# Attention of a small tower: score matmuls on 32-row strips in pairs, value matmuls on 32-column strips, and a new order of every engine's step

## The diff under test

- Scores: queries (`q_t`) and keys (`k_masked`) lie so that a quarter's 4 heads have 32 rows, two heads for each 128-token half (`m`). The mask is now on the keys and has two values (even and odd head), so one VectorE instruction for each sequence takes the place of four. A matmul has 32 rows and 256 moving columns; those of two quarters, on different row strips and in different banks, alternate.
- Values: the values are stationary, padded with zeros to 32 columns for each head, and the turned probabilities move. Two heads add up in one strip of 32 output partitions and four strips are written in turn, so attention comes out already turned. A second set of the same 16 matmuls, with a constant `head_ones`, gives the sums.
- Sums: they are turned back, inverted by VectorE, widened to 256 columns, turned again and multiplied in; the turn of `attn` and its ScalarE copy go.
- Exponentials: for even quarters as before (4 ScalarE instructions); for odd quarters VectorE subtracts the maxima (`differences`), the differences are turned, and ScalarE's move out of PSUM is the exponential.
- ScalarE instead of VectorE now computes `new_base` and `x2`; the copy of the logits is gone, and the routing reads them from PSUM.
- The pipeline is deeper by two stages (`ahead`, `past`, and `halved` for weights), all scores of a sequence belong to one step, every engine's step is in a new order, and the last steps are written out instead of looped.

```diff
...
-                    step(*(sequence(i + d) for d in (2, 1, 0, -1, -2)), unit_of(i, FIRST_I), unit_of(i, FIRST_I + 2))
+                    step(*(sequence(i + d) for d in (3, 2, 1, 0, -1, -2, -3)), *(unit_of(i, FIRST_I + n) for n in (0, 2, 3)))
...
-            straight(LAST_I, LAST_I + 2)
-            loop(LAST_I + 2, SEQS - 2, False)
-            straight(SEQS - 2, SEQS + 2)
+            straight(LAST_I, SEQS + 3)
...
-            def scores(at, q):
-                n = 4 * at.i + q
-                if q == 0:
+            eng.wait_ge(fold_sb, 3)
+            def scores(at, two):
+                if two == 0:
                     eng.wait_ge(k_sb, at.i + 1)
-                eng.wait_ge(q_sb, n + 1)
-                wait(eng, exp_sb, n - 1)
-                s = S[q % 2]
-                eng.matmul(s[:, :], identb[:, :], causal[:, :], start=True, stop=False)
+                wait(eng, exp_sb, 2 * at.i + two)
+                wait(eng, dif_sb, 2 * at.i + two)
+                for q in (2 * two, 2 * two + 1):
+                    eng.matmul(S[q % 2][:, :], identb[:, :], causal[:, :], start=True, stop=False, skip_group_check=True)
+                for m in range(KC):
+                    for q in (2 * two, 2 * two + 1):
+                        group = slice(q * ROWS, (q + 1) * ROWS)
+                        mm = eng.matmul(S[q % 2][:, m * 2 * P:(m + 1) * 2 * P], q_t[group, at.u, m, :],
+                                        k_masked[group, at.u, m * 2 * P:(m + 1) * 2 * P], start=False, stop=(m == KC - 1),
+                                        skip_group_check=True)
+                        if m == KC - 1:
+                            mm.then_inc(s_ps, 1)
+            def probs_turn(at, q):
+                eng.wait_ge(dif_sb if q % 2 else exp_sb, 2 * at.i + q // 2 + 1)
+                wait(eng, pT_sb, 4 * at.i + q - 1)
                 for h in range(QH):
-                    mm = eng.matmul(s[:, h * P:(h + 1) * P], q_masked[:, q * QH + h, :], k_t[:, at.u, q // 2, :],
-                                    start=False, stop=(h == QH - 1))
-                mm.then_inc(s_ps, 1)
-            def probs_turn(at, q):
-                n = 4 * at.i + q
-                eng.wait_ge(exp_sb, n + 1)
-                wait(eng, pT_sb, n - 1)
-                for h in range(QH):
-                    mm = eng.transpose(PT[q % 2][:, h * P:(h + 1) * P], probs[:, q % 2, h * P:(h + 1) * P], ident[:, :])
+                    mm = eng.transpose(PT[q % 2][:, h * P:(h + 1) * P], probs[:, q, h * P:(h + 1) * P], ident[:, :])
                 mm.then_inc(pT_ps, 1)
-            def weigh_values(at, q):
-                n = 4 * at.i + q
-                eng.wait_ge(pT_sb, n + 1)
-                if q == 0:
+            def weigh_values(at, two):
+                eng.wait_ge(pT_sb, 4 * at.i + 2 * two + 2)
+                if two == 0:
                     eng.wait_ge(v_sb, at.i + 1)
-                    wait(eng, attn_sb, at.i)
-                for h in range(QH):
-                    c = (q * QH + h) * VW
-                    mm = eng.matmul(AV[:, c:c + AVN], probs_t[:, q % 2, h * P:(h + 1) * P], v_one[:, at.u, c:c + AVN],
-                                    start=True, stop=True)
+                    wait(eng, av_sb, at.i)
+                for col in (0, D):
+                    for b in range(2):
+                        for j in range(QUARTERS):
+                            h = 8 * two + 2 * j + b
+                            turned = probs_t[:, h // QH, (h % QH) * P:(h % QH + 1) * P]
+                            if col == 0:
+                                mm = eng.matmul(AV[j * ROWS:(j + 1) * ROWS, two * P:(two + 1) * P],
+                                                v_half[:, at.u, h * ROWS:(h + 1) * ROWS], turned, start=(b == 0),
+                                                stop=(b == 1), skip_group_check=True)
+                            else:
+                                mm = eng.matmul(AV[j * ROWS:(j + 1) * ROWS, D + two * P:D + (two + 1) * P],
+                                                head_ones[:, b * ROWS:(b + 1) * ROWS], turned, start=(b == 0),
+                                                stop=(b == 1), skip_group_check=True)
                 mm.then_inc(av_ps, 1)
...
+            def step(ahead, early, front, mid, back, chosen, past, measured, split, halved):
                 if mid is not None:
+                    scores(mid, 0)
                 if back is not None:
+                    weigh_values(back, 1)
+                if chosen is not None:
+                    eng.wait_ge(attn_sb, chosen.i + 1)
+                    wait(eng, c_idx, chosen.i)
                     for c in range(KC):
                         mm = eng.matmul(OB[:, D:2 * D], attn_t[:, c, :], wo_s[:, c, :], start=(c == 0), stop=(c == KC - 1))
                     mm.then_inc(o_ps, 1)
+                if split is not None and split.u == 0:
+                    eng.wait_ge(e_diag, split.k + 1)
+                    eng.wait_ge(v_sb, mid.i + 1)
+                    if front is not None:
+                        eng.wait_ge(f_bn, front.i + 1)
+                    eng.matmul(VB[:, 0:D], onesb[:, :], exponent_diag.rearrange("p a b -> p (a b)"),
+                               start=True, stop=True).then_inc(e_all, 1)
                 if mid is not None:
+                    probs_turn(mid, 0)
+                if front is not None:
+                    eng.wait_ge(z_sb, front.i + 1)
+                    wait(eng, q_sb, front.i)
+                    wait(eng, k_sb, front.i)
+                    eng.transpose(FB[0:ZN, 0:P], z[:, 0:ZN], ident[:, :]).then_inc(zT_ps, 1)
+                if early is not None:
+                    eng.wait_ge(emb_in[early.u], 32 * (early.k + 1))
+                    wait(eng, q_sb, early.i - 1)
+                    wait(eng, k_sb, early.i - 1)
+                    eng.transpose(FB[:, P:2 * P], pair_emb[:, early.u, :], ident[:, :]).then_inc(embT_ps, 1)
+                if mid is not None:
+                    probs_turn(mid, 1)
+                if back is not None:
+                    eng.wait_ge(av_sb, back.i + 1)
+                    wait(eng, hid_sb, back.i)
+                    turn(OB, av_row[:, D:2 * D], sumT_ps)
+                if mid is not None:
+                    scores(mid, 1)
+                if back is not None:
+                    eng.wait_ge(wide_sb, back.i + 1)
+                    turn(OB, wide_rec, norm_ps)
                 if front is not None:
                     eng.wait_ge(yT_sb, front.i + 1)
+                    if early is not None:
+                        eng.wait_ge(embT_sb, early.i + 1)
                     for m in range(4):
                         mm = eng.matmul(FB[:, m * P:(m + 1) * P], zqk_s[:, m * P:(m + 1) * P], y_t[0:ZN, :],
                                         start=True, stop=True)
                     mm.then_inc(qk_ps, 1)
+                if chosen is not None:
+                    eng.wait_ge(x2_sb, chosen.i + 1)
+                    if mid is not None:
+                        eng.wait_ge(pT_sb, 4 * mid.i + 2)
+                    turn(PT[1], x2[:, chosen.u, :], x2T_ps)
                 if mid is not None:
+                    weigh_values(mid, 0)
                 if front is not None:
+                    eng.wait_ge(sum_sb, front.i + 1)
                     wait(eng, v_sb, front.i)
                     if split is not None and split.u == 0:
                         eng.wait_ge(e_max, split.k + 1)
                     eng.matmul(VB[:, 0:D], y_t[0:ZN, :], zv_s[:, :], start=True, stop=True).then_inc(v_ps, 1)
                 if early is not None:
                     eng.wait_ge(embT_sb, early.i + 1)
+                    wait(eng, sum_sb, early.i)
+                    wait(eng, v_sb, early.i - 1)
+                    eng.matmul(VB[:, D:2 * D], emb_t[:, :], proj_s[:, :], start=True, stop=True).then_inc(h_ps, 1)
                 if mid is not None:
+                    probs_turn(mid, 2)
+                if chosen is not None:
+                    eng.wait_ge(x2T_sb, chosen.i + 1)
+                    if back is not None:
+                        eng.wait_ge(attn_sb, back.i + 1)
                     for c in range(KC):
                         mm = eng.matmul(OB[:, D:D + RN], x2_t[:, c, :], rw_s[:, c, :], start=(c == 0), stop=(c == KC - 1))
                     mm.then_inc(lg_ps, 1)
+                if mid is not None:
+                    wait(eng, x2T_sb, mid.i - 1)
+                    probs_turn(mid, 3)
...
             def exps(at, q):
-                n = 4 * at.i + q
-                eng.wait_ge(max_sb, n + 1)
-                wait(eng, pT_ps, n - 1)
+                n = 2 * at.i + q // 2
+                eng.wait_ge(max_even, n + 1)
                 for h in range(QH):
-                    act = eng.activation(probs[:, q % 2, h * P:(h + 1) * P], S[q % 2][:, h * P:(h + 1) * P], ACT.Exp,
-                                         bias=minus_max[:, q % 2, h:h + 1])
```

(130 more changed lines are left out.)

300 lines of the change are left out of this document (95 added, 205 removed).

## The computation

```python
h = 0.5 * (weight[h1(x)] @ proj + weight[h2(x)] @ proj)             # [32, 128, 256]
y = layernorm(layernorm(h)) * ln_w + ln_b
q, k, v = y @ wq, y @ wk, y @ wv                                    # 16 heads of 16
attn = softmax(q @ k.T / 4 + causal) @ v                            # per head, 128 x 128
h = h + (attn @ wo + layernorm(h))
n = layernorm(h)
top_w, top_idx = top_k(softmax(n @ router_w.T), 2)
h = h + sum over the two experts of top_w * (silu(n @ gate.T) * (n @ up.T)) @ down.T
```

## The kernel as it stood

| what | value |
|---|---|
| time, median of 3 runs | 995.5 us (994.82 to 996.13) |
| the profiled execution | 994.79 us, span 992.7 us |
| busy, share of the span | PE 93%, PEld 79%, DVE 62%, ACT 53%, POOL 48% |
| granted TensorE clock, mean | 0.969 of full |
| `hidden` (L1078), once for each sequence | x32, starts from 47.2 to 475.5 us |
| 430 to 444 us, a step without expert weights | PE busy 14.00 of 14.00 us, DVE 10.29, ACT 8.68 |

### One profiled run, no edit

How to read it: one execution, slowest core, us unless ns; L and a number is a source line. 1 busy time by engine, 2 the same in 40 slices (tenths; PEclk the granted TensorE clock), 3 DMA queues, 4 the chain that set the end, 5 groups by cost and what they waited for, 6 DMA issues and landing times. The chain is left out here.

```text
span 992.7 us, 26963 instructions
## 1 busy us (share of the span) xinstructions
PE 923.5 (93%) x7297; PEld 780.2 (79%) x7298; DVE 617.9 (62%) x1665; ACT 524.5 (53%) x1363; POOL 480.6 (48%) x710
## 2 busy tenths in 40 slices
PE   3999999999999999999329999999999999999996
PEld 1899999888888989999216777777777777777774
DVE  2677789999999987776793444444444444444443
ACT  1566667888888888666113333333333333333332
POOL 3333344676676677442343444444444444444442
PEclk9999999999999999999559999999999999999999
DMA  2436631000000000000001222222222222222222
GB/s 62 192 106 206 195 130 29 18 26 27 20 20 27 27 17 25 28 27 23 17 11 28 39 42 42 42 40 39 38 41 42 42 39 41 38 42 42 42 40 25
DMA packets 28955, 49.01 MB, mean 49 GB/s; under 512 B 5136, under 2 KB 23312, under 8 KB 27888
## 3 DMA queue, kind: packets, MB, share of 16 engines
q0 software_dynamic: 15680, 20.80, 13.5%
q1 hardware_dynamic: 13232, 27.68, 8.1%
HBM read 30.60 MB, written 17.86 MB: 49 GB/s over the span
## 5 line engine op out<-in xcount | busy, mean ns | idle before, releaser
L750 PE MATMUL bank<-gu_all,region 128*128 x1704 | 267.6, 314 | 1.1 <-ACT region L914 0.8
L750 PEld LDWEIGHTS bank<-gu_all,region 128*128 128x128 f16 x1704 | 165.4, 98 | 87.5 <-issue 4.7
L549 POOL DMA_INDIRECT out_hidden<-region,row_idx x71 | 113.6, 1601 | 159.0 <-DVE region L1263 158.2
L1242 DVE SCALAR_TENSOR_TENSOR region<-bank,up_gain,region 128x352 f32<-128x352 f32 x142 | 82.8, 584 | 151.4 <-ACT region L924 151.4
L924 ACT ACTIVATE region<-bank,gate_gain 128x352 f32<-128x352 f32 x142 | 78.5, 553 | 181.8 <-PE bank L750 176.5
L771 PE MATMUL bank<-down_all,region 128*128 (+1 forms) x1278 | 151.5, 272 | 1.4 <-DVE region L1250 1.4
L807 ACT ACTIVATE region<-bank,region 128x128 f32<-128x128 f32 x512 | 143.7, 376 | 11.6 <-DVE region L983 9.6
L600 PEld LDWEIGHTS bank<-region 128*128 128x128 f32 x1024 | 135.7, 193 | 7.7
L600 PE MATMUL bank<-region 128*128 128x128 f32 x1024 | 136.1, 276 | 0.0
L621 PEld LDWEIGHTS bank<-region 128*128 128x128 f32 x1024 | 127.8, 192 | 8.5 <-ACT region L839 6.1
L621 PE MATMUL bank<-region 128*128 128x96 f32 x1024 | 133.5, 273 | 0.7 <-ACT region L839 0.7
(11 more groups left out here) (191 smaller groups left out, 1335.5 us busy)
## 6 DMA issues: line engine op xcount, KB each, us to landing
gu_all<-in_gate_up SPq DMA_DIRECT2D x8, 1408.0 KB, 7.1
down_all<-in_down SPq DMA_DIRECT2D x8, 768.0 KB, 9.3
normed_tokens<-x_row SPq DMA_DIRECT2D x32, 129.0 KB, 2.3
out_hidden<-hidden SPq DMA_DIRECT2D x32, 128.0 KB, 2.2
region<-normed_tokens,tok_idx POOLq DMA_INDIRECT x71, 2.9
out_hidden<-region,row_idx POOLq DMA_INDIRECT x71, 3.9
region<-in_emb,gathered_idx POOLq DMA_INDIRECT x64, 2.5
region<-in_wq SPq DMA_DIRECT2D x1, 256.0 KB, 3.0
```

The costliest lines, as they stand in the source:

```text
L549: eng.indirect_dma_start(out=out, out_offset=bass.IndirectOffsetOnAxis(ap=row_idx[:, at.u:at.u + 1], axis=0), in_=y_s[:, at.u, :], in_offs ...
L750: mm = eng.matmul(bank[2 * half + g][:, 0:HALF], xe_t[:, at.u, (x_part * KC + c) * P:(x_part * KC + c + 1) * P], gu_parts[:, e, c, half, w ...
L1242: eng.scalar_tensor_tensor(out=h_s[:, half, :], in0=bank[2 * half + 1][:, 0:HALF], scalar=up_gain[:, bass.ds(at.i, 1)], in1=silu[:, half, ...
```

## Measured

Change in run time: +0.24%.

The changed kernel takes 998.1 us (median of 20 runs, 995.1 to 1003.3 without one disturbed run); the kernel before took 995.6 us (20 runs). The ratio is 1.0024, 95% interval 1.0014 to 1.0034: slower by a quarter of a per cent, where 952 us was forecast. The profiled execution took 1001.4 us, at the long end.

What follows compares the result with a forecast made beforehand. TensorE, busy 96.7 of 100 us, was taken to set the pace over the sequences. Per step 1.8 + 3.5 + 0.2 - 7.0 = -1.5 us, over 31 steps -46 us, plus a few us of filling: 952 us, 80% range 925 to 988.

Steps and rivals of the forecast that it cites:

- Scores 1.8 us if the strips run side by side, values and sums half of the one-by-one cost, 3.5 us: TensorE, each step over the sequences: scores 3.6 to 1.8 us; values and sums 3.5 us, 7.0 one by one.
- The feared case, strips one after another: TensorE's strips don't run side by side: a step gains 3.6 us plus 0.2 for turns, about 1113 us; slower 0.11.
- All of TensorE's gain is therefore on the path: Stage over the sequences: VectorE and ScalarE end near 11 us, below TensorE's 12.3, so its 1.5 us a step counts fully.
- VectorE ends near 11: VectorE's step, from 13.1 us: drops three maskings (2.0 us) and x2 (1.0 us), gains two subtractions (1.4 us).
- New waits may take 0.1 to 0.5 us: Between scores, maxima and exponentials: new waits of 0.1 to 0.5 us, against slack from all four quarters in one step.
- Two more steps of filling cost a few us: Filling and draining of the deeper pipeline: two more steps, partly empty, cost a few us.

Runs made afterwards that it cites:

- the one run that was to remove it: On the changed kernel, VectorE's down-weight measure and exponent instructions moved ahead of the norm statistics of `early`, the clamp left out: 988.5 us, ratio to before 0.9948.

## Afterwards

### Why the prediction was wrong

The main cause of the outcome: TensorE was relieved as forecast, but the gain arrived only in the steps without expert weights (13.4 us down to 11.5), while the steps with expert weights got longer, from 14.5 to about 15.8 us, above all because the new order of the engines' queues put GpSimd's gathers ahead of a result that VectorE waits for, and a store that had become late ahead of the load of the last expert's weights. These 18 steps took 23.2 us more where 27 less were forecast; that is 50 us, and the whole miss is 46. The evidence is two moves of order that take no work away. With GpSimd's embedding gather moved to the end of its step, the kernel took 984.8 us in place of 998.1; with the expert weights' load issued before the late store, 990.1 us. With both, and with VectorE's exponent instructions moved and one of them (a clamp of two columns) left out, it took 973.4 us, a ratio to the kernel before of 0.978.

- "Scores 1.8 us if the strips run side by side, values and sums half of the one-by-one cost, 3.5 us": right in kind. Scores went from 3.6 to 2.1 us a step, close to the 1.8; values and sums from 3.4 to 2.0 us, not 3.5, so that term was too careful. Against that, about 0.6 us a step for changing between full size and strips was not in the sum. TensorE's gain was 1.9 to 2.0 us in a step where it sets the pace, against 1.5 forecast; that it is so near is two errors that partly cancel. The feared case, strips one after another, was far off.
- "All of TensorE's gain is therefore on the path": this is the step that failed. It compared busy times, TensorE's 12.3 us with VectorE's and ScalarE's near 11, and took the largest for the length of the step. The kernel before already spoke against it: steps without expert weights took 13.4 us, a pair of steps with them 29.0 us, 2.2 us more than twice 13.4, though TensorE has only one matmul of 0.11 us more to do there. After the change no engine set the pace of these steps by its busy time: in four of the 18, TensorE was busy for 85%, VectorE 83%, ScalarE 73%, GpSimd 64%. VectorE waited up to 1.69 us for GpSimd's inverse root, which stood behind two gathers; a VectorE instruction of two columns took 1.48 us instead of 0.17, since a 1.5 us subtraction of GpSimd ran; ScalarE then waited 1.88 us for the scale, and TensorE 1.4 to 1.7 us behind both. In the kernel before these two small instructions met no subtraction (0.42 and 0.17 us); the one that did, the scaling of `x` on VectorE, took 0.99 us in place of 0.40.
- "VectorE ends near 11": mis-sized. It was busy for 13.2 us a step, as before. Two instructions that grew by 1.25 and 1.3 us, each in every second step, took back 1.3 us, and 0.3 us is the widening of the sums' reciprocals, which the forecast had left out. In steps without expert weights, where nothing blocks it, VectorE's work fell by 0.8 us, not 2.
- "New waits may take 0.1 to 0.5 us": mis-sized. A step with expert weights lost the 1.9 us that TensorE gained and 1.3 us more, so that the waits there are worth about 3.2 us a step.
- "Two more steps of filling cost a few us": the first sequence ended 11.2 us later in the profiled execution. About 6 us of it look like the deeper pipeline and about 5 us like TensorE's half clock at the start, 24 us long instead of 7: the kernel with the exponent instructions moved, whose half clock there lasted 7 us, ended the first sequence 6.1 us later than the kernel before. And nothing was said of the load order: the deeper pipeline makes the routing weights one step later, a store waits for them, the load of the last expert waits for the store, and VectorE for the load, 6.5 us; the step took 21.9 us, and with the load issued earlier 11.8 us and the whole 8 us less.

TensorE's clock is not the cause. It dipped to its lower level, 1.2 GHz, after TensorE's waits, a mean of 0.89 of full in four such steps. With the exponent instructions moved, it stayed at full, 2.4 GHz, from 143 to 372 us, and a pair of steps still took 30.4 us, against 29.0 before the change; TensorE was busy for 24 us of it. With 16 matmuls a step added to keep TensorE busy the clock was full too and the steps took 15.6 us (999.5 us); but there TensorE had about 15 us of work, so that run alone proves little. In the changed kernel the dips lengthened single steps by up to about 1.2 us.

Nor is it the amount of work on one engine: with VectorE's searches cut by 2.1 us a step the kernel took 994.1 us, with ScalarE's scaling cut by 1.7 us 992.3 us. With both it took 984.9 us: 3.8 us of work less a step on two engines gave as much as moving one gather.

The Trainium skill's page "SBUF — State Buffer", under "Who interferes with whom", says that GpSimd and VectorE share a port pair by an exclusive lock: whichever issues first has it for its whole instruction, and the other is fully blocked. It says this of VectorE's copies, casts and `tensor_scalar` in their two-port modes and of instructions with two inputs in SBUF, and that a `tensor_reduce` on this chip never contends. The traces agree: the two-column `tensor_scalar` ends with the subtraction, the `tensor_tensor` with two SBUF inputs is held as well, and the search over 1408 columns took 1.61 us beside a subtraction as it did before the change. When the clamp was left out, the next small instruction took 1.16 us in its place. The page "TensorEngine Tiling (Array Packing)" says under "Key Properties" that tiles can load and multiply in parallel; sixteen value instructions in 0.46 us, against 0.11 us each before, agree with that.

What stays open: with all three moves a pair of steps with expert weights takes 28.7 us, and took 29.0 before the change, so that TensorE's 1.9 us a step are still not felt there. Putting the first row maxima ahead of the routing reciprocal didn't help (977.9 us), but it didn't remove ScalarE's wait for them either (1.1 us before, 1.0 after), as VectorE then waited for TensorE's scores. Which hand-over holds these steps, and how much of it is the 1.16 us instruction that is left, was not settled. A run with GpSimd's subtractions taken away was not made, so that what the blocking costs the kernel is not shown: the one run that was to remove it moved most of it to other instructions.

### What to carry to other kernels

Where three engines stand above 85% in a stretch, the busiest one's gain is not the stretch's gain: follow each queue through one step and ask what stands ahead of every small instruction that another engine waits for. When a pipeline gets deeper, list what each store and load waits for, since a result that comes a step later can hold a transfer that seems to have nothing to do with it. And look at what VectorE does beside long GpSimd tensor instructions: in this kernel reads of PSUM and the reduces over SBUF kept their times, while small copies and scalings in SBUF took up to 1.5 us. Placing the long ones beside the former is the idea to try; no run here did it by design.

### What the runs showed of the hardware

- Column strips: an fp32 value instruction of 128 moving columns and 32 output columns takes 29 ns from start to start (16 in 0.46 us), where one of 96 moving columns over the full width took 109 ns. Row strips in pairs gave less: 1.07 us for eight instructions of 256 columns is 134 ns each, against 217 ns for the full-height ones before (four in about 0.87 us).
- A change between full-size instructions, row strips and column strips delays the next start by about 0.09 us (309 ns against 216 ns behind a 512-column mask, 200 ns against 109 ns behind an fp32 turn).
- A VectorE instruction of 128x2 elements can take 1.5 us when it meets a GpSimd tensor instruction of 1.5 us; row maxima over 512 columns read from PSUM took 0.68 us throughout, and a search over 1408 columns of SBUF 1.61 us.
- The spread grew from 1.8 us over 20 runs to 8.2 us. Part of that may be the start: in the profiled executions of the changed kernel and its variants TensorE ran at half clock there for 7 to 24 us, and the longer it did, the later, by and large, the first `hidden` came, from 53.3 to 59.7 us.
